# Attention with relative positions: no tail columns, 64-row transposes over three PSUM banks, a shared copy of the position product

**Trace summary.** How to read it: one execution, slowest core, us unless ns; L and a number is a source line. 1 busy time by engine, 2 the same in 40 slices (tenths; PEclk the granted TensorE clock), 3 DMA queues, 4 the chain that set the end, 5 groups by cost and what they waited for, 6 DMA issues and landing times. The chain is left out here.

```text
span 4912.9 us, 111359 instructions
## 1 busy us (share of the span) xinstructions
PE 4598.8 (94%) x42376; PEld 3086.3 (63%) x42376; DVE 3864.4 (79%) x7469; ACT 3970.4 (81%) x5063; POOL 661.9 (13%) x740
## 2 busy tenths in 40 slices
PE   7789797869999999999999999999999999978996
PEld 4467565536666666666666666666666666656674
DVE  7689654848888888888888888888888888867676
ACT  3377543649999999999999999999999999964542
POOL 3255432520000000000000000000000000002120
PEclk9999898979999999999999999999999999989998
DMA  6787433789999999999999999999999999961112
GB/s 185 206 193 178 109 103 124 237 273 335 359 363 342 360 356 347 345 352 357 351 355 358 340 347 360 348 361 359 357 340 352 359 339 341 338 216 43 43 34 69
DMA packets 521306, 1367.50 MB, mean 278 GB/s; under 512 B 54080, under 2 KB 238528, under 8 KB 515968
## 3 DMA queue, kind: packets, MB, share of 16 engines
q1 hardware_dynamic: 494016, 1320.13, 76.9%
q0 software_dynamic: 18112, 32.56, 2.6%
q10 hardware_dynamic: 8704, 8.39, 0.9%
HBM read 707.53 MB, written 653.33 MB: 277 GB/s over the span
## 5 line engine op out<-in xcount | busy, mean ns | idle before, releaser
L2247 DVE TENSOR_TENSOR f_lo<-f_t_ps,f_hi 128x512 f16<-128x512 f32 x2048 | 1319.6, 686 | 362.2 <-ACT f_hi L2291 308.8
L2297 ACT ACTIVATE f_s<-f_s,f_neg_max 128x1024 f32<-128x1024 f32 x1024 | 1171.8, 1144 | 3.1 <-DVE f_neg_max L2240 2.9
L2189 PE MATMUL f_t_ps<-f_id,f_s 128*128 128x128 f32 x8192 | 1121.9, 280 | 9.4 <-DVE f_lo L2247 9.4
L2285 ACT ACTIVATE f_g<-f_g_ps 128x1024 f32<-128x1024 f32 x1024 | 1051.4, 1027 | 90.9 <-PE f_g_ps L2144 49.9
L2189 PEld LDWEIGHTS f_t_ps<-f_id,f_s 128*128 128x128 f32 x8192 | 871.8, 140 | 377.4 <-issue 296.1
L2291 ACT ACTIVATE f_hi<-f_t_ps 128x1024 f16<-128x1024 f32 x1024 | 1050.6, 1026 | 13.2 <-PE f_t_ps L2189 12.4
L2233 DVE CUSTOM_DVE_ANT_0 f_s<-f_s_ps,f_s,f_run_max 128x1024 f32<-128x1024 f32 x768 | 979.9, 1276 | 32.1 <-issue 18.7
L2201 PE MATMUL f_o_ps<-f_v,f_hi 128*128 128x129 f16 x8192 | 651.2, 221 | 0.4 <-ACT f_hi L2291 0.4
L2137 PE MATMUL f_g_ps<-first_p,first_qv 128*128 128x512 f16 (+1 forms) x2240 | 617.8, 365 | 28.6 <-DMA first_p<-p_tab 20.4
L2171 PE MATMUL f_s_ps<-f_k,f_qc 128*128 128x512 f16 x2048 | 611.8, 380 | 26.5 <-DVE f_run_max L2233 25.7
L2201 PEld LDWEIGHTS f_o_ps<-f_v,f_hi 128*128 128x128 f16 x8192 | 563.8, 98 | 12.1 <-ACT f_hi L2291 0.5
(11 more groups left out here) (230 smaller groups left out, 5819.7 us busy)
## 6 DMA issues: line engine op xcount, KB each, us to landing
f_s<-g_tab SPq DMA_DIRECT2D x1024, 512.0 KB, 6.1
g_tab<-f_g SPq DMA_DIRECT2D x768, 512.0 KB, 4.8
g_tab<-f_g SPq DMA_DIRECT2D x256, 576.0 KB, 4.4
qk_t<-qkv_qk_o SPq DMA_DIRECT2D x32, 512.0 KB
q_tab<-tab_qo SPq DMA_DIRECT2D x16, 1024.0 KB, 5.2
win_q<-qk_t POOLq DMA_DIRECT2D x60, 256.0 KB, 8.3
win_v<-v_strips SPq DMA_DIRECT2D x64, 224.0 KB
v_strips<-qkv_v_o SPq DMA_DIRECT2D x128, 88.0 KB
```

What stands on the lines that cost most here:

```text
L2189: tr = nc.tensor.transpose(t_ps[:, k, :], s_sb[:, n % RING, k * P:(k + 1) * P], id_sb[:])
L2247: nc.vector.tensor_tensor(lo_sb[:, n % 2, ks], t_ps[:, ks], hi_sb[:, n % 2, ks], ALU.subtract).then_inc(lo_half, 1)
L2285: nc.scalar.activation(g_sb[:, c * CH:(c + 1) * CH], g_ps[:], ACT.Copy).then_inc(g_copied, 1)
L2297: nc.scalar.activation(s_sb[:, n % RING], s_sb[:, n % RING], ACT.Exp, bias=neg_max[:, t % 2:t % 2 + 1], scale=sc).then_inc(exped, 1)
```

**Starting point.**

- time, median of 3: 4915.91 us (4907.15 to 4916.09)
- the profiled execution's own time: 4914.82 us
- its span: 4912.9 us
- granted TensorE clock, mean: 0.977
- busy over the span: PE, DVE, ACT: 94%, 79%, 81%
- busy from 2500 to 3100 us: PE, DVE, ACT: 594.56, 503.87, 577.83 us of 600
- DMA from 2500 to 3100 us: share 0.98, 352 GB/s

**Computes.**

```python
content_score = jnp.einsum('bshd,bthd->bhst', q + u_bias, k)
pos_score = jnp.einsum('bshd,thd->bhst', q + v_bias, p)
padded = jnp.pad(pos_score, ((0, 0), (0, 0), (0, 0), (1, 0)))
padded = padded.reshape(B, H, S + 1, S)
pos_score = padded[:, :, 1:].reshape(B, H, S, S)      # rel_shift
score = (content_score + pos_score) / np.sqrt(D)
attn = jax.nn.softmax(score, axis=-1)
ctx = jnp.einsum('bhst,bthd->bshd', attn, v).reshape(B, S, D)
```

**Change tried.** The position table gets one column beyond the 4096 in place of 128; this column is computed into a spare column of the output's PSUM bank, taken to SBUF with the output by VectorE and put in place by GpSimd. The bank of the tail goes to the transposed quarter, which now has three banks. A transpose of 128 rows becomes two of 64 rows, each to a bank of its own. In odd quarters ScalarE copies the first 512 columns of the position product and VectorE the other 512, at the head of VectorE's even steps. Some waits between the write to the table, its reads and the output's bank are changed to match.

```diff
...
     POS = 12
-    W = seq + P
+    W = seq + 1
+    LEAD = POS // QT
...
         r_sum = m.sb("r_sum", [P, 2])
-        o_all = m.sb("o_all", [P, 2, VW])
+        o_all = m.sb("o_all", [P, 2, VW + 1])
...
         g_ps = m.psum("g_ps", [P, CH])
-        tail_ps = m.psum("tail_ps", [P, 512])
         s_ps = m.psum("s_ps", [P, CH])
-        t_ps = m.psum("t_ps", [P, 8, P])
+        t_ps = m.psum("t_ps", [P, 3, 8, HD])
...
         placed, g_copied = m.sem("placed"), m.sem("g_copied")
...
         o_copied, o_step, ctx_made = m.sem("o_copied"), m.sem("o_step"), m.sem("ctx_made")
...
         def head_of(g):
...
             return g // batches, g % batches
...
+        def helped(n):
...
+            return max(n + 1, 0) // 2
...
+        def bank_of(n, i):
...
+            return (2 * n + i) % 3
...
+        def banks(n):
...
+            return sorted((bank_of(n, 0), bank_of(n, 1)))
...
+        def by_half(tile):
...
+            return tile.rearrange("p k (a q) -> p a k q", a=2)
...
         def _(sp):
...
             def write_g(n):
                 t, c = n // QT, n % QT
-                wide = CH + (P if c == QT - 1 else 0)
+                wide = CH + (1 if c == QT - 1 else 0)
                 sp.wait_ge(g_copied, n + 1)
+                if n % 2:
+                    sp.wait_ge(g_helped, helped(n))
+                if c == QT - 1:
+                    sp.wait_ge(edge_made, t + 1)
                 if n >= 4 * QT:
-                    sp.wait_ge(added, n - 4 * QT + 1)
+                    sp.wait_ge(added, n - 4 * QT + (QT if c == 0 else 1))
...
             def read_pos(n):
...
             for n in range(N + 3):
+                last = n % QT == QT - 1
+                if n >= 3 and last:
+                    read_pos(n - 3)
...
                     write_g(n)
-                if n >= 3:
+                if n >= 3 and not last:
...
                     pe.wait_ge(g_copied, n)
+                    if n % 2 == 0:
+                        pe.wait_ge(g_helped, helped(n - 1))
...
                 def parts(lo, hi):
...
-                def high(to, lo, hi):
+                def high(to, lo, hi, fresh=True):
...
                         nc.tensor.matmul(to[:, x0 - lo:x1 - lo], qv_sb[:, g % 2, q], p_sb[:, h % 2, 0, shift + x0:shift + x1],
-                                         start=(x0 == lo), stop=False, skip_group_check=True)
+                                         start=(fresh and x0 == lo), stop=False, skip_group_check=True)
...
                 def low(to, lo, hi, half):
...
                     if c == QT - 1:
-                        high(tail_ps[:, 0:P], seq, W)
+                        if t >= 1:
+                            pe.wait_ge(o_copied, t)
+                        high(o_ps[:, VW:VW + 1], seq, W, fresh=t < LEAD)
...
                     if c == QT - 1:
-                        low(tail_ps[:, 0:P], seq, W, 1)
+                        low(o_ps[:, VW:VW + 1], seq, W, 1)
...
             def turn(n):
                 pe.wait_ge(exped, n + 1)
+                if n >= 1:
+                    pe.wait_ge(lo_half, 2 * n - 1)
                 for k in range(8):
-                    if n >= 1 and k % 4 == 0:
-                        pe.wait_ge(lo_half, 2 * n - 1 + k // 4)
-                    tr = nc.tensor.transpose(t_ps[:, k, :], s_sb[:, n % RING, k * P:(k + 1) * P], id_sb[:])
+                    for half, bank in enumerate(banks(n)):
+                        src = slice(half * HD, (half + 1) * HD)
+                        tr = nc.tensor.transpose(t_ps[:, bank, k], s_sb[src, n % RING, k * P:(k + 1) * P], id_sb[src, src])
...
             def weigh(n):
...
                     pe.wait_ge(v_in[g % 2], 32 * (g // 2 + 1))
-                if c == 0 and t >= 1:
-                    pe.wait_ge(o_copied, t)
+                if c == 0:
+                    pe.wait_ge(o_copied, LEAD + t)
...
         def _(dve):
+            def copy_second_bank(n):
+                t, c = n // QT, n % QT
+                dve.wait_ge(placed, n + 1)
+                if t >= 1:
+                    dve.wait_ge(g_out[c], 16 * t)
+                nc.vector.tensor_copy(g_sb[:, c * CH + CH // 2:(c + 1) * CH], g_ps[:, CH // 2:CH]).then_inc(g_helped, 1)
...
             def add_max(n):
...
             def low_part(n):
                 dve.wait_ge(hi_made, n + 1)
-                for half in range(2):
-                    ks = slice(half * 4, half * 4 + 4)
-                    nc.vector.tensor_tensor(lo_sb[:, n % 2, ks], t_ps[:, ks], hi_sb[:, n % 2, ks],
-                                            ALU.subtract).then_inc(lo_half, 1)
+                for i in range(2):
+                    bank = bank_of(n, i)
+                    half = banks(n).index(bank)
+                    nc.vector.tensor_tensor(by_half(lo_sb[:, n % 2])[:, half], t_ps[:, bank],
+                                            by_half(hi_sb[:, n % 2])[:, half], ALU.subtract).then_inc(lo_half, 1)
...
+            def take_first_edge(j):
+                dve.wait_ge(placed, QT * (j + 1))
+                if j >= 2:
+                    dve.wait_ge(edge_made, j - 1)
+                nc.vector.tensor_copy(o_all[:, (j + LEAD) % 2, VW:VW + 1], o_ps[:, VW:VW + 1]).then_inc(o_copied, 1)
...
             def take_output(t):
                 dve.wait_ge(weighed, QT * (t + 1))
-                nc.vector.tensor_copy(o_all[:, t % 2], o_ps[:, 0:VW]).then_inc(o_copied, 1)
+                dve.wait_ge(edge_made, min(t + LEAD - 1, n_tiles))
+                wide = VW + 1 if t + LEAD < n_tiles else VW
+                nc.vector.tensor_copy(o_all[:, t % 2, 0:wide], o_ps[:, 0:wide]).then_inc(o_copied, 1)
...
             def finish(t):
                 par = t % 2
-                dve.wait_ge(o_copied, t + 1)
+                dve.wait_ge(o_copied, LEAD + t + 1)
...
-            for n in range(1 - AHEAD, N + 2):
+            for n in range(1 - POS, N + 2):
+                if n <= 0 and n % QT == 0:
+                    take_first_edge((n + POS) // QT - 1)
+                if n % 2 == 0 and n - 1 + POS < N:
+                    copy_second_bank(n - 1 + POS)
...
                     act.wait_ge(g_out[c], 16 * t)
-                if c == QT - 1:
-                    nc.scalar.activation(g_sb[:, seq:W], tail_ps[:, 0:P], ACT.Copy)
-                nc.scalar.activation(g_sb[:, c * CH:(c + 1) * CH], g_ps[:], ACT.Copy).then_inc(g_copied, 1)
+                mine = CH // 2 if n % 2 else CH
+                nc.scalar.activation(g_sb[:, c * CH:c * CH + mine], g_ps[:, 0:mine], ACT.Copy).then_inc(g_copied, 1)
...
             def high_part(n):
...
                     act.wait_ge(weighed, n - 1)
-                nc.scalar.activation(hi_sb[:, n % 2], t_ps[:], ACT.Copy).then_inc(hi_made, 1)
+                first, second = banks(n)
+                if n >= 1 and second - first == 2:
+                    act.wait_ge(lo_half, 2 * n)
+                nc.scalar.activation(by_half(hi_sb[:, n % 2]), t_ps[:, first:second + 1:second - first], ACT.Copy
+                                     ).then_inc(hi_made, 1)
...
             def exponentials(n):
...
             nc.gpsimd.memset(qh_sb[:, :, seq:seq + 2], 0.0).then_inc(zeros_made, 1)
+            def edge(j):
+                pool.wait_ge(o_copied, j + 1)
+                if j >= 1:
+                    pool.wait_ge(g_out[QT - 1], 16 * j)
+                nc.gpsimd.tensor_copy(g_sb[:, seq:W], o_all[:, (j + LEAD) % 2, VW:VW + 1]).then_inc(edge_made, 1)
...
+            for j in range(LEAD):
+                edge(j)
...
                 h, b = head_of(t // tiles)
+                if t + LEAD < n_tiles:
+                    edge(t + LEAD)
...
     v_tab = scratch("v_tab", (heads, P, tiles, 2 * HD + 1), F16)
-    g_tab = scratch("g_tab", (4, P, seq + P))
+    g_tab = scratch("g_tab", (4, P, seq + 1))
...
     def ctx_out(b, h, i):
```

More of the change, by code:

```diff
@@ L2006, in flash_phase @@
         placed, g_copied = m.sem("placed"), m.sem("g_copied")
+        g_helped = m.sem("g_helped")
         scored, added, maxed, exped = m.sem("scored"), m.sem("added"), m.sem("maxed"), m.sem("exped")
@@ L2009, in flash_phase @@
         o_copied, o_step, ctx_made = m.sem("o_copied"), m.sem("o_step"), m.sem("ctx_made")
+        edge_made = m.sem("edge_made")
         stored = [m.sem(f"stored{p}") for p in range(2)]
```

**Effect.** The edit cost 3.7% of the run time.

The changed kernel takes 5097.66 us (5088.05 to 5102.31, 4 runs), beside 4915.36 us for the kernel before: 182 us more, a ratio of 1.0372 (95% interval 1.0352 to 1.0392). The profiled execution has a span of 5100.4 us against 4912.9.

The account below looks back on a forecast made before the run. The prediction took a ring of waits in attention, not one engine, as the bound. VectorE's copy lengthens it by 0.61 us, making tiles 13.88 instead of 12.8 us: 1.06 us for each of 256 tiles, some 270 us, so 5,180 us, range 5,080 to 5,240.

Parts of the forecast that it names:

- a ring of waits bounds the kernel and not an engine: In attention, waits over VectorE, TensorE and ScalarE set the time: 6.33 us for two quarters, two such rings interleaved.
- the copy pushes the addition by 0.61 us: VectorE's copy, about 690 ns with some 0.08 us overlapped, delays the other ring's addition; that ring grows to 6.94 us.
- the ring with the shortened ScalarE copy gives nothing back: ScalarE's copy is halved in every second quarter, in one of two rings; no gain, since both share engines in fixed order.
- the ring doesn't contain the transposes: TensorE's transposes in attention get shorter, but were held to lie outside the ring of waits, so no gain was counted.
- The ring's length before, 6.33 us: One turn in attention, from VectorE's addition at 2599.44 us to its low part's end at 2605.77, for two quarters.
- 13.88 us a tile: Attention time for a tile of four quarters after the change, 2 x 6.94 us, against 12.8 us before.
- the tail columns' going is a plain gain: At each attention tile's end, 278 ns on ScalarE and the tail's matmuls go; no cost was set against this.
- The case for a gain: If the attention ring has slack, VectorE's 2.7 + 0.34 us a quarter sets the pace: about 4,775 us; faster, chance 0.13.

**Why the time rose, and where the prediction was right and wrong.**

The main cause is VectorE's copy of 512 columns of the position product. It stands in VectorE's fixed order between the low part and the addition of maximum that heads a ring of waits, a closed circle of instructions on several engines, each of which waits for the one before it: addition, content and position product on TensorE, ScalarE's copy and high part, VectorE's low part, the copy, the next addition. With the table's rows kept at 4224 columns, the change without this copy (ScalarE copying all columns) takes 4851 us and with it 5077 us: 226 us for 512 copies, 0.44 us each.

The rest of the account, with these rows: one edge column instead of 128 gives 16 us (4918 to 4902), the 64-row transposes another 51 (4902 to 4851), and going to the table's rows of 4097 columns then takes 21 (5077 to 5098). Together -16 - 51 + 226 + 21 = 180 us. Such steps add up whatever their order, but each is worth what it is only there: with rows of 4097 columns the copy is worth 119 us (4978 to 5098), since the kernel without it loses more to the table. The medians of the kernel that took 4851 us are good to some 15 us. The kernels with one edge column and rows of 4224 have zeros in place of the next query's values in the shifted rows, which changes their output and not the bytes moved from the fifth tile on.

**That a ring of waits bounds the kernel and not an engine: right for the changed kernel, not shown for the one before.** After the change TensorE is busy 516 of 600 us, VectorE 524 and ScalarE 490. In the whole change with rows of 4224 columns 244 of 255 tiles take 13.5 us, twice a ring of 6.74 us. Before the change TensorE was busy 594.56 of 600 us, and its content product waited for VectorE's maximum, a link of the ring, only 4.9 us of 500. TensorE's own work thus fills the 3.14 us of a quarter as well. With the copy and the 128-row transposes together the ring is 6.85 us; less 0.60 for the copy, that is an estimate of 6.25 us for the ring before, beside the 6.28 us that two quarters took. The two bounds lie so close that taking the ring for the only one did no harm to the sum; that was luck, as a ring with slack would have swallowed part of the copy.

**That the copy pushes the addition by 0.61 us, and the ring with the shortened ScalarE copy gives nothing back: right.** The copy takes 681 ns and pushes the addition by 0.60 us. ScalarE's shorter copies ended in waiting for TensorE. That it is the copy's place that costs is shown in part: with the copy moved behind the addition, at equal work, the kernel took 5069 us, 28 less, and the usual tile 13.0 us instead of 13.5. There the position product waits for the copy, 12.9 us of 500, and starts 0.25 us later behind the addition than where no copy lies between; what else holds that kernel at 5069 us was not taken apart.

**That the ring doesn't contain the transposes: wrong.** It was read from the names in the ring and not from what ended each wait. Before the change ScalarE's high part starts at 2603.42 us, 1.02 us after its copy, when both the copy (at 2603.43) and the transposes (at 2603.38) have just ended:

```profile
2602.29 1.09 PE L2189 MATMUL f_t_ps<-f_id,f_s 128*128 128x128 f32 x8
```

After it, the high part follows its copy by 0.92 us. With the 128-row transposes put back in the whole change, the high part starts 0.04 us behind their end, the ring is 6.85 instead of 6.74 us, and the time 5150 instead of 5098 us. These 53 us were missing in the sum. In the kernels without the copy the 64-row transposes gain as much (51 us), but there TensorE, busy 593 of 600 us with the 128-row ones and 564 with the others, may be what they relieve.

**The ring's length before, 6.33 us: 0.05 us too long.** It was measured from a start to the low part's end, but the kernel before repeats after 3.14 us a quarter, from start to start, 6.28 us for two. Over 512 rings that is some 25 us. With the 53 us it makes 78 of the 82 us by which the forecast of 5,180 us was too high: 13.88 us a tile stood for a mean of 13.57.

**That the tail columns' going is a plain gain: wrong, though small in this sum.** A table with rows of 4097 columns is slower to use. With the tail alone changed the kernel takes 4993 us, and with the same kernel's rows 4224 columns apart 4902 us. The DMA engines move 337 instead of 351 GB/s over the middle of the attention, at a share of 1.01 instead of 0.98, writes land in 6.2 instead of 4.8 us, the reads that wait for them go out late, and VectorE's addition stands. In the whole change only 21 of these 91 us show; the slower ring asks less of the DMA engines, whose share is 0.95 with rows of 4224 and 0.98 with rows of 4097.

**That the time lies within 5,080 to 5,240 us: partly luck.** The loss by the table's rows is in no term of the prediction, and with the rows kept at 4224 columns the change takes 5077 us, just below that range.

**The case for a gain, about 4,775 us if VectorE's work set the pace:** its sum is off, as 2.7 + 0.34 is 3.04 us a quarter and not 3.08, which gives some 4,750 us. It did not come about, as VectorE is busy 524 of 600 us.

The Trainium skill says in "TensorE: Matmul & The Clock Gate", Part 3: Packing small matmuls, that matmuls in different row groups run at the same time. The traces agree: sixteen transposes of 64 rows span 0.65 to 0.71 us, eight of 128 rows 1.09 us, for the same number of columns in all (sixteen times 64, eight times 128).

What in the rows of 4097 columns slows the DMA engines stays open. It isn't that written rows begin at odd multiples of 4 bytes: 4225 columns in the kernel before gave 4922 against 4918 us. Rows of 8193 columns, whose shifted reads are 32,768 bytes apart, gave 4922 against 4917 us. Reads exactly 16,384 bytes apart, and rows without a gap between them, were not tried alone. The Trainium skill, in "DMA: Bandwidth & Descriptors", Latency and other measured facts, tells of slow transfers at large powers of two from a row distance of 512 KiB up; no run here has such a distance, and the runs at 16 and 32 KiB don't settle a mechanism. The new order of SyncE's reads and writes has no run of its own either.

**What to carry to other kernels.**

Before work is moved from one engine to another, follow the ring of waits and see where in the receiver's fixed order the new instruction will stand; idle time on the receiver says little if the instruction lands between two members of the ring. Look at the busy share of each engine beside the ring's length, as both can bound a kernel at once: here TensorE was busy 594.56 of 600 us in a ring of about the same length. Time a ring from start to start, and at each start ask which of its inputs came last and which came just before: a second input that ends within 0.1 us is a member too. And when engines are made faster, look at what the DMA engines then have to carry: here they were at a share of 0.98 before anything was changed.

**What the runs showed of the hardware.**

- The rate that the DMA engines reach depended on how a table lies in DRAM. With one edge column alone it was 338 GB/s at a share of 1.01 with rows of 4097 columns, and 348 GB/s at a share of 0.98 with rows of 4224 (2500 to 3100 us). Over 1300 to 4300 us it was 337 and 347 GB/s; rows of 4224 here:

```profile
DMA packets 288835, 1040.76 MB, mean 347 GB/s; under 512 B 35222, under 2 KB 38806, under 8 KB 284367
...
g_tab<-f_g SPq DMA_DIRECT2D x703, 512.0 KB, 4.9
```

- Rows that begin at odd multiples of 4 bytes cost the writes next to nothing: with rows of 4225 columns 5.0 us to landing against 4.8 with 4224, and 4922 against 4918 us.
- A copy of 512 columns of float32 from PSUM took VectorE 681 ns and ScalarE 598 ns in the changed kernel, and one of 1024 columns took ScalarE 1025 ns.
- The granted clock stayed at 1.00, 2.4 GHz, from 2500 to 3100 us with TensorE busy 516 of 600 us, as with 594.56 of 600 before.
